# Decoder layer kernel, first self attention: memory scores from two 64-row tiles, a step's two row tiles scored together

### What does this kernel compute?

```python
q = (x @ Wq.T + bq).reshape(-1, TOTAL, K_DIM)          # TOTAL = 48, K_DIM = 16
q = _ln(q, gq, bq_ln)
key = jnp.concatenate([keys, keys[:H]], axis=0)        # 48 heads x 64 keys x 16
key = key / jnp.linalg.norm(key, axis=-1, keepdims=True)
scores = jnp.einsum('bnd,nkd->bnk', q, key)
_, topi = jax.lax.top_k(flat, TOP_K)                   # TOP_K = 8
sc = jax.nn.softmax(flat + -1000000.0 * mask, axis=-1).reshape(scores.shape)
out = jnp.einsum('bnk,nkd->bnd', sc, value)
...
```

### What does the change do?

A step pair m (both token tiles of one group of 8 heads) is now scored in one go by four matmuls. Each uses 64 rows of the array and 256 columns: half i of the group's rows (4 heads) against the 256 columns that are not zero for them. The half i writes bank i of one PSUM tile of two banks, the token tile t the half-bank t. The pair is scored at even ticks and ScalarE copies all of it, 1024 elements a partition, in one instruction at odd ticks, with the halves and the token tiles exchanged on the way. The PSUM scores have one such buffer, the SBUF scores two. The readers of the scores (top 8, marking, exponentials) read the same elements at new addresses.

```diff
--- before.py
+++ after.py
@@ -353,7 +353,8 @@
         qs, ve, r, nw = (sc.sb(n, [P, NT, TOTAL]) for n in ("q_sum", "q_var", "q_rstd", "q_newton"))
         mx, d8 = sc.sb("top8", [P, 2, 8, 8]), sc.sb("top8_shifted", [P, 2, 8, 8])
         s8, r8, nb = (sc.sb(n, [P, 2, 8]) for n in ("sum8", "one_by_sum8", "minus_top"))
-        rep, e, em, sS = (sc.sb(n, [P, k, 8 * NK]) for n, k in (("chosen", 2), ("probs", 2), ("kept", 3), ("scores", 3)))
+        rep, e, em = (sc.sb(n, [P, k, 8 * NK]) for n, k in (("chosen", 2), ("probs", 2), ("kept", 3)))
+        sS = sc.sb("scores", [P, 2, NT, 8 * NK])
         wT = sc.sb("wT", [P, PR, S])
         hk, hq = sc.sb("hk", [P, H // 2, S]), sc.sb("hq", [P, H // 2, S])
         ex, at = sc.sb("ex", [P, 4 * S]), sc.sb("at", [P, 2, 8, P])
@@ -362,7 +363,7 @@
         stats, mv = sc.sb("stats", [P, 2, NT, 6]), sc.sb("mean_var", [P, 2, NT, 2])
         lve, rstd, mr = (sc.sb(n, [P, 2, NT]) for n in ("ln_ve", "ln_rstd", "ln_mean_rstd"))
         power = sc.sb("ln_power", [P, NT])
-        score = [sc.ps(f"score{i}") for i in range(2)]
+        score = sc.ps("score", (P, 2, 512))
         turn, single = sc.ps("turned"), sc.ps("single")
         double = [sc.ps(f"double{i}", (P, 1024)) for i in range(2)]
         (s_set, s_xT, s_xTs, s_q, s_qb, s_sq, s_qs, s_ve, s_lnq, s_r0, s_nw, s_r, s_qn, s_qTp, s_qT, s_sc, s_sS, s_mx, s_rep, s_d8, s_e8, s_s8, s_r8, s_nb, s_e, s_un, s_em,
@@ -534,12 +535,18 @@
         def tensor(pe):
             pe.wait_ge(s_set, 2)
 
-            def scores(n):
-                b, c, t = n // NS, n % NS // 2, n % 2
+            def scores(m):
+
+                b, c = m // QC, m % QC
                 pe.wait_ge(s_qT, 3 * b + c // 2 + 1)
-                if n >= 2:
-                    pe.wait_ge(s_sS, n - 1)
-                nc.tensor.matmul(score[n % 2][:, :], qT[:, b % 2, c, t * P:(t + 1) * P], kblk[:, c % 4, :], start=True, stop=True).then_inc(s_sc, 1)
+                if m >= 1:
+                    pe.wait_ge(s_sS, m)
+                for t in range(NT):
+                    for i in range(2):
+                        r = slice(64 * i, 64 * i + 64)
+                        ins = nc.tensor.matmul(score[:, i, S * t:S * t + S], qT[r, b % 2, c, t * P:(t + 1) * P], kblk[r, c % 4, S * i:S * i + S],
+                                               start=True, stop=True)
+                ins.then_inc(s_sc, 1)
 
             def turn_kept(n):
                 pe.wait_ge(s_em, n + 1)
@@ -641,26 +648,27 @@
                     if use[0] == "C":
                         mixed(use)
                 if 0 <= T + 2 < NS * NB:
-                    scores(T + 2)
+                    if T % 2 == 0:
+                        scores((T + 2) // 2)
                 for use in order.get((T, "single"), ()):
                     alone(use)
 
         def scalar(act):
             nc.scalar.preload_act_table_set("natural_log_exp_and_others")
 
-            def copy_scores(n):
-                act.wait_ge(s_sc, n + 1)
-                if n >= 3:
-                    act.wait_ge(s_rep, n - 2)
-                    act.wait_ge(s_e, n - 2)
-                nc.scalar.copy(sS[:, n % 3, :], score[n % 2][:, :]).then_inc(s_sS, 1)
+            def copy_scores(m):
+                act.wait_ge(s_sc, m + 1)
+                if m >= 2:
+                    act.wait_ge(s_rep, 2 * m - 2)
+                    act.wait_ge(s_e, 2 * m - 2)
+                nc.scalar.copy(sS[:, m % 2, :, :].rearrange("p t (i k) -> p i t k", i=2), score[:, :, :].rearrange("p i (t k) -> p i t k", t=NT)).then_inc(s_sS, 1)
 
             def probs(n):
                 act.wait_ge(s_nb, n + 1)
                 if n >= 2:
                     act.wait_ge(s_un, n - 1)
                 for k in range(8):
-                    ins = nc.scalar.activation(e[:, n % 2, k * NK:(k + 1) * NK], sS[:, n % 3, k * NK:(k + 1) * NK], ACT.Exp,
+                    ins = nc.scalar.activation(e[:, n % 2, k * NK:(k + 1) * NK], sS[:, n // 2 % 2, n % 2, k * NK:(k + 1) * NK], ACT.Exp,
                                                bias=nb[:, n % 2, k:k + 1], scale=1.0 / TINY)
                 ins.then_inc(s_e, 1)
 
@@ -733,7 +741,8 @@
                 if (b := block_at(T, -12)) is not None:
                     rstd_q(b)
                 if 0 <= T + 1 < NS * NB:
-                    copy_scores(T + 1)
+                    if T % 2 == 1:
+                        copy_scores((T + 1) // 2)
                 if 0 <= T - 1 < NS * NB:
                     top_probs(T - 1)
                     probs(T - 1)
@@ -747,12 +756,12 @@
         def vector(dve):
 
             def tops(n):
-                dve.wait_ge(s_sS, n + 1)
+                dve.wait_ge(s_sS, n // 2 + 1)
                 if n >= 2:
                     dve.wait_ge(s_nb, n - 1)
                     dve.wait_ge(s_d8, n - 1)
                 for k in range(8):
-                    ins = nc.vector.max(mx[:, n % 2, k, :], sS[:, n % 3, k * NK:(k + 1) * NK])
+                    ins = nc.vector.max(mx[:, n % 2, k, :], sS[:, n // 2 % 2, n % 2, k * NK:(k + 1) * NK])
                 ins.then_inc(s_mx, 1)
 
             def replace(n):
@@ -760,7 +769,7 @@
                 if n >= 2:
                     dve.wait_ge(s_un, n - 1)
                 for k in range(8):
-                    ins = nc.vector.match_replace(rep[:, n % 2, k * NK:(k + 1) * NK], mx[:, n % 2, k, :], sS[:, n % 3, k * NK:(k + 1) * NK], 1.0)
+                    ins = nc.vector.match_replace(rep[:, n % 2, k * NK:(k + 1) * NK], mx[:, n % 2, k, :], sS[:, n // 2 % 2, n % 2, k * NK:(k + 1) * NK], 1.0)
                 ins.then_inc(s_rep, 1)
 
             def sum_tops(n):
```

### What did one profiled run look like?

How to read it: one execution, slowest core, us unless ns; L and a number is a source line. 1 busy time by engine, 2 the same in 40 slices (tenths; PEclk the granted TensorE clock), 3 DMA queues, 4 the chain that set the end, 5 groups by cost and what they waited for, 6 DMA issues and landing times. The chain is left out here.

```text
span 5690.8 us, 113130 instructions
## 1 busy us (share of the span) xinstructions
PE 4883.2 (86%) x38113; PEld 3663.6 (64%) x38113; DVE 2957.1 (52%) x12817; ACT 2929.3 (51%) x6767; POOL 1850.3 (33%) x2230
## 2 busy tenths in 40 slices
PE   5899999996995999993899999879999985888794
PEld 3677777775553777772677777757776763455563
DVE  3766666673563344442244444447777772445224
ACT  1867777772663333330455555447777762444233
POOL 1666666663121344443122221102222220111343
PEclk6999999997997999996899999979999996999897
DMA  1000000000012111111588888622222222000224
GB/s 28 3 7 9 9 9 9 7 3 26 29 36 50 38 34 34 34 32 36 137 194 192 194 191 192 154 86 86 86 92 86 88 62 85 23 28 30 59 63 134
DMA packets 648520, 383.53 MB, mean 67 GB/s; under 512 B 276195, under 2 KB 633995, under 8 KB 647696
## 3 DMA queue, kind: packets, MB, share of 16 engines
q1 hardware_dynamic: 639088, 359.47, 24.6%
q0 software_dynamic: 8864, 16.83, 1.0%
HBM read 236.79 MB, written 141.19 MB: 66 GB/s over the span
## 5 line engine op out<-in xcount | busy, mean ns | idle before, releaser
L2559 ACT ACTIVATE xa_E<-xa_E,xa_neg_max 128x256 f32<-128x256 f32 x1024 | 436.8, 501 | 61.4 <-DVE xa_neg_max L2632 61.4
L2628 DVE CUSTOM_DVE_ANT_0 xa_E<-xa_scores,xa_mask 128x256 f32<-128x256 f32 x1024 | 373.1, 420 | 83.0 <-PE xa_scores L2493 83.0
L663 ACT ACTIVATE sa_probs<-sa_scores,sa_minus_top 128x64 f32<-128x64 f32 x1536 | 386.2, 342 | 0.2
L2145 ACT ACTIVATE sa_E<-sa_E,sa_top 128x256 f32<-128x256 f32 x512 | 218.3, 497 | 273.0 <-DVE sa_top L2215 273.0
L461 POOL TENSOR_TENSOR sa_kept<-sa_probs,sa_chosen 128x512 f32<-128x512 f32 x192 | 244.1, 1271 | 213.1 <-ACT sa_probs L663 203.4
L2481 PE MATMUL xa_turned<-xa_ident,xa_E 128*128 128x128 f32 x2048 | 293.2, 279 | 23.3 <-DVE xa_wT L2615 10.5
L1477 POOL TENSOR_TENSOR ff_act<-ff_act,ff_masks 128x512 f32<-128x512 f32 x128 | 162.2, 1267 | 452.8 <-DVE ff_act L1645 443.0
L1638 DVE TENSOR_TENSOR ff_gate_up_second<-ff_gate_up_first,ff_change 128x512 f32<-128x512 f32 x128 | 88.0, 687 | 410.0 <-PE ff_change L1534 344.3
L763 DVE MATCH_REPLACE8 sa_chosen<-sa_top,sa_scores 128x64 f32<-128x64 f32 x1536 | 300.8, 208 | 0.3 <-issue 0.2
L2493 PE MATMUL xa_scores<-xa_KM,xa_QT 32*128 32x256 f32 x2048 | 291.1, 401 | 2.1 <-DVE xa_max L2628 1.1
L2481 PEld LDWEIGHTS xa_turned<-xa_ident,xa_E 128*128 128x128 f32 x2048 | 226.1, 141 | 100.2 <-ACT xa_E L2559 74.9
(11 more groups left out here) (532 smaller groups left out, 13537.3 us busy)
## 6 DMA issues: line engine op xcount, KB each, us to landing
xa_mask<-in_mask_Bx16xSxS_ff_dram SPq DMA_DIRECT2D x256, 256.0 KB, 3.0
rpe_q_rows<-sa_rows_out SPq DMA_DIRECT2D x64, 512.0 KB, 3.8
rpe_k_rows<-sa_rows_out SPq DMA_DIRECT2D x64, 512.0 KB, 5.6
sa_sums<-rpe_sums SPq DMA_DIRECT2D x64, 512.0 KB, 4.9
sa_bq<-rpe_q_rows SPq DMA_DIRECT2D x192, 94.0 KB, 4.2
sa_bk<-rpe_k_rows SPq DMA_DIRECT2D x192, 94.0 KB, 4.2
rpe_sums<-sa_E SPq DMA_DIRECT2D x384, 47.0 KB, 2.1
ff_x<-act SPq DMA_DIRECT2D x48, 256.0 KB, 3.6
```

The costliest lines, as they stand in the source:

```text
L663: ins = nc.scalar.activation(e[:, n % 2, k * NK:(k + 1) * NK], sS[:, n % 3, k * NK:(k + 1) * NK], ACT.Exp, bias=nb[:, n % 2, k:k + 1], sca ...
L2145: ins = nc.scalar.activation(E[:, 4 * (m % 2) + a, t, :], E[:, 4 * (m % 2) + a, t, :], ACT.Exp, bias=top[:, m % 2, a, t:t + 1])
L2559: ins = nc.scalar.activation(e, e, ACT.Exp, bias=ntop[:, n % 4, i, t:t + 1], scale=1.0)
L2628: nc.vector.tensor_tensor_reduce(out=E[:, n % 6, t, :], in0=s_bank[n % 3][:, t * S:(t + 1) * S], in1=mask[:, g % 4, i, t, :], scale=1.0, s ...
```

### How fast was the old version?

| | |
|---|---|
| time, median of 3 | 5675.16 us |
| the profiled execution's own time | 5692.5 us |
| its span | 5690.8 us |
| mean granted TensorE clock | 0.922 |
| TensorE busy | 4883.2 us (86%) |
| VectorE busy | 2957.1 us (52%) |
| ScalarE busy | 2929.3 us (51%) |
| GpSimd busy | 1850.3 us (33%) |

### Did it help?

New time over old: 0.9943, so faster.

The changed kernel takes 5645.47 us (median of 4, 5642.19 to 5648.77) against 5675.34 us (median of 4, 5672.81 to 5686.78) for the kernel before in the same measurement: ratio 0.9943, 95% interval 0.9926 to 0.9961, so 22 to 42 us less. Forecast were 5632 us, between 5595 and 5672.

What follows compares the result with a forecast made beforehand. The prediction took TensorE as close to bound in the first self attention. It added 45 us from score pairs and 5 us from the copy, less 7 us for the slow spell: 43 us less, 5632 us, between 5595 and 5672.

Steps and rivals of the forecast that it cites:

- A pair saves 0.75 us, 72 us of TensorE in all: First self attention, TensorE: overlapping 64-row score products save 0.75 us a pair, times 6 pairs times 16 blocks, 72 us.
- the lower bound that the 64-row pair products had given: Score pair at the ratio of the same stage's 64-row products: 1.10 us instead of 1.72, saving 0.62 us.
- TensorE waits 4.40 us for hq, the operand of the pair product, while ScalarE is behind: First self attention, once a block: TensorE waits 4.40 us and runs slower afterwards; savings just before only lengthen the wait.
- Four pairs in six count, 45 us: First self attention: savings in two pairs before the hq wait are lost; about four in six count, some at lower clock: 45 us.
- One longer copy instead of two saves 5 us more: ScalarE's score copy: about 1.01 instead of 2 × 0.585 us a pair, counting near the hq wait alone, some 5 us.
- A longer wait may lengthen the slow spell, 7 us off: First self attention: a longer TensorE wait for hq may lengthen the slow spell behind it; 7 us taken off the gain.
- The way to the other side: Halves hardly overlap; single score buffer makes TensorE or VectorE wait about 0.3 us a pair: 5705 us; chance of slower 0.10.

### Why was the prediction nearly right in time, and where its steps failed?

The measured gain, 30 us with an interval of 22 to 42 us, lies between the forecast 43 us and its half, and the main cause was the forecast one: two 64-row tiles on different rows and banks overlap on TensorE, so that the scores of two steps hold it for 1.07 us instead of 1.72. With the pairing kept and the old 128-row products put back the kernel took 5673.3 us, as before, against 5645.5 us with the tiles. The sum was too large for three reasons, one step was wrong in kind, and some 10 us of the gain were in no step.

- **"A pair saves 0.75 us, 72 us of TensorE in all": mis-sized.** The pair itself holds TensorE for 1.07 us instead of 1.72 us, a saving of 0.65 us and near the lower bound that the 64-row pair products had given. The overlap is not the part that fell short: records start in couples 7 ns apart, read as one of either half, and couples of 256 columns advance by 0.22 us, as one 128-row product does. What the forecast had no term for are the ends: the first and the last couple of records of a pair take 0.32 and 0.31 us. The 64-row pair products of the kernel before show the same, 0.21 us for the first couple of records against 0.11 for the next. The products around it then take 1.75 us more in a block of six pairs (1.18 us at full clock). TensorE's held time fell from 72.12 to 69.08 us a block, 0.51 us a pair, 49 us over 96 pairs.
- **"TensorE waits 4.40 us for hq, the operand of the pair product, while ScalarE is behind": the wrong engine.** With eight exponentials a step cut to one, ScalarE's busy time fell by a quarter and the block stayed at 75.2 us. The wait is VectorE's: in its order the statistics of a norm stand ahead of hq, and they wait for GpSimd's sa_z, what that norm is taken of, at the end of 22 us of GpSimd work without a pause. With the statistics one tick later the wait and the half clock behind it vanished, and the changed kernel went from 5645 to 5558 us. TensorE's row in the trace of the kernel before names VectorE's hq as what ended the wait, and nothing in it points to ScalarE; VectorE's own rows just before show 3.23 us of waiting for sa_z.
- **"Four pairs in six count, 45 us": right in kind, too high.** While the order of VectorE behind GpSimd sets the pace, part of what TensorE saves becomes waiting: waits rose by 1.43 us a block (1.83 more for ScalarE's copies, 0.40 less for hq). The block is 1.61 us shorter out of 3.04 us less work, about half. Eleven blocks run at that pace; they and the run-out behind them gave 20 to 21 us, and the first sublayer ended 14 and 22 us sooner than in two traces of the old program, which differ by 7 us before the fifth block.
- **"One longer copy instead of two saves 5 us more": not seen.** The copy took 1.01 us as forecast, but with the pairing and the old products the block stayed at 76.8 us and the time at 0.9996 of the old (0.9986 to 1.0005, which would still allow 5 us).
- **"A longer wait may lengthen the slow spell, 7 us off": did not come.** The wait for hq went from 4.40 to 3.97 us, and the half-clock stretch still falls on the pair product and the sums behind it.
- **The way to the other side** was that the halves hardly overlap and the single score buffer stalls its users. The pair takes 1.07 instead of 1.72 us, so they do; and from 500 to 1200 us the score products show no idle time before them, nor does VectorE wait for the copied scores, so the single buffer cost neither anything there.

About 10 us of the 30 were in no step. They lie in the last sublayer, 918.8 us in the changed kernel and 928.9 and 946.2 us in two executions of the old program, whose code there is the same. Waits of 5 to 6 us that no semaphore ends would account for part. With the pairing and the old products that sublayer took 920.8 us, so the tiles can account for 2 us of it at most in these traces. The forecast came close in part by luck: this stood in for a stage gain that it had put too high. Whether it belongs to the new program or to chance is open.

### What carries over to other kernels?

When a saving on the busiest engine shrinks, do not stop at the engine that its remaining wait names. Read that engine's own rows back to its own wait, through the order in which its work is written: here a statistic that nobody needed for a tick stood ahead of the operand that TensorE needed, and one number in the order took the changed kernel from a ratio of 0.9943 to 0.9780 of the old kernel's time, some 90 us and three times the change under study. Small row tiles do pay, but price them with their two ends and the products on both sides: here a full overlap would have given 0.86 us a pair, and at full clock 0.47 were left (4.02 − 1.18 us over six pairs). And test a saving once more after the bigger stall is removed: the same change was worth 30 us before that and, with the statistics moved in both kernels, 4.7 us (5562.7 and 5558.0 us), not clear of the scatter.

### What did the runs show of the hardware?

- Two 64-row f32 products of 128 columns of weights and 256 moving columns, on different rows and banks, overlap in full (records start in couples 7 ns apart, and couples follow at 0.22 us, as single 128-row records do). With only four couples in a row the whole runs 1.6 times as fast (1.72 / 1.07 us), not twice, since the first and the last take 0.1 us more each. The Trainium skill, "TensorEngine Tiling (Array Packing)", PSUM Bottleneck, says that after a speed-up of four times by tiling the copy out of PSUM may become the bottleneck. The traces agree in part at a speed-up of 1.6: TensorE's waits for ScalarE's copies of wT and qT out of PSUM rose from 0.29 to 2.12 us a block, and once the larger stall was out of the way they took 1.83 of the 4.02 us that the scores saved; for the copy of the scores themselves it showed no wait.
- Changing between 64-row and 128-row products cost the products around a pair about 0.2 us more at full clock (1.18 us over six pairs), of which 0.09 us lie just before it.
- Behind a wait of 4 us a block (here up to 817.61 us) TensorE had the granted clock 0.50, which is 1.2 GHz, and 1.00, 2.4 GHz, from 826 us on. The windows of the changed kernel:

```profile
816.00:825.00 9.00, 7.39 (x38) 6.68 (x39) 6.96 (x39) 3.48 (x11) 6.60 (x10) 0.50 0.01 3
826.00:886.00 60.00, 58.87 (x392) 47.71 (x390) 39.66 (x269) 46.24 (x126) 38.39 (x52) 1.00 0.01 3
```

  Without the wait the block was 7.7 us shorter in the changed kernel: 3.9 us are the wait, and 3.7 us the products that no longer ran at half clock. Here a stall of TensorE was worth about twice its length.
- The same program differed from itself by 17 us in one sublayer between two executions, so two single traces cannot place a difference of 30 us. The steady blocks repeat: eleven of them took 845.2 us in both traces.
